# Join of two attention stages in finer stretches, plain scores with neighbouring queries, first loads from two queues

### What does this kernel compute?

```python
qg = x @ Wq; q, gate = qg[..., :256], qg[..., 256:]      # 8 heads of 32
k, v = x @ Wk, x @ Wv                                    # 2 key/value heads
scores = einsum(rope(q), rope(k)) / sqrt(32)             # per head 512 x 512
out = softmax(scores) @ v * silu(gate)
x1 = x = layernorm(x + out @ Wo)
for l in range(2):
    x = x + local_attention(shift(x) @ wqkv[l]) @ wo[l]  # windows of 64, l2 norms of q and k
    h = layernorm(shift(x)) @ w1[l] + b1[l]
    a, g = split(h)
    x = x + (a * gelu(g)) @ w2[l] + b2[l]
x = layernorm(x1 + x)
```

### What was edited?

Three parts. In `scores` the query tile is 128 neighbouring queries instead of every fourth, and the row of maxima is written by four transfers of 128 values (4 bytes per partition) instead of one (16 bytes per partition). At the start ScalarE issues the three loads of wq, wk and wv on its own queue and then runs a tanh on a constant; TensorE waits for ident alone, and for the other loads just before the pieces that use them; VectorE's wait for xtok moves to the end of its head. In the join every step of the windowed attention yields twice (SyncE once) instead of once at its end, and `drain` of each engine advances by other counts.

```diff
--- before.py
+++ after.py
@@ -95,9 +95,10 @@
 Early = namedtuple("Early", "load prepare")
 
 
-def advance(program):
-
-    next(program, None)
+def advance(program, stretches=1):
+
+    for _ in range(stretches):
+        next(program, None)
 
 
 def global_attention(nc, io, sems, memory, xtok, xs, ident):
@@ -168,6 +169,8 @@
     rstd = sb("a_rstd", [P, 2, TT])
     mhalf = sb("a_mhalf", [P, TT])
 
+    ident_in = sems.enter_context(nc.semaphore("ident_in"))
+    wqkv_in = sems.enter_context(nc.semaphore("wqkv_in"))
     consts_in = sems.enter_context(nc.semaphore("consts_in"))
     xtok_in = sems.enter_context(nc.semaphore("xtok_in"))
     consts_set = sems.enter_context(nc.semaphore("consts_set"))
@@ -180,7 +183,7 @@
     dup_ready = signal("dup_ready", 2)
     s_done = signal("s_done", 2 * H)
     max_ready = signal("max_ready", 2 * H)
-    mrow_in = signal("mrow_in", H, unit=16)
+    mrow_in = signal("mrow_in", H * TT, unit=16)
     st_done = signal("st_done", H * TT)
     exp_ready = signal("exp_ready", H * TT)
     pv_done = signal("pv_done", KV * TT)
@@ -213,10 +216,7 @@
             sp.sem_inc(s.sem, s.lead * s.per * s.unit)
         x_dram = io["x"].rearrange("b (t p) c -> b p t c", p=P)
         sp.dma_start(xstage[:], x_dram[0]).then_inc(x_loaded.sem, 16)
-        sp.dma_start(ident[:], io["ident"]).then_inc(consts_in, 16)
-        sp.dma_start(wqkv[:, 0:H * D], io["wq"][:, 0:H * D]).then_inc(consts_in, 16)
-        sp.dma_start(wqkv[:, H * D:NQK], io["wk"]).then_inc(consts_in, 16)
-        sp.dma_start(wqkv[:, NQK:NQKV], io["wv"]).then_inc(consts_in, 16)
+        sp.dma_start(ident[:], io["ident"]).then_inc(ident_in, 16)
         sp.dma_start(wgate[:], io["wq"][:, H * D:2 * H * D]).then_inc(consts_in, 16)
         sp.dma_start(rope[:], io["rope"].rearrange("(t p) a r -> p t a r", p=P)).then_inc(consts_in, 16)
         sp.dma_start(wo[:], io["wo"].rearrange("(g p) c -> p g c", p=P)).then_inc(consts_in, 16)
@@ -226,13 +226,14 @@
         def max_rows(n):
 
             for h in range(H):
-                sp.wait_ge(mrow_in.sem, mrow_in.at(n, h))
+                sp.wait_ge(mrow_in.sem, mrow_in.at(n, h * TT))
                 sp.sem_inc(passed, 1)
                 sp.wait_ge(st_done.sem, st_done.past(n, (h + 1) * TT))
                 sp.sem_inc(passed, 1)
-                sp.wait_ge(max_ready.sem, max_ready.at(n, 2 * h + 2))
-                sp.dma_start(qT[SPLIT:SPLIT + 1, h, :].bitcast(F32).rearrange("o (p t) -> o p t", t=TT),
-                             nmax[:, h:h + 1, :].bitcast(F32)).then_inc(mrow_in.sem, 16)
+                for t in range(TT):
+                    sp.wait_ge(max_ready.sem, max_ready.at(n, 2 * h + t // 2 + 1))
+                    sp.dma_start(qT[SPLIT:SPLIT + 1, h, t * P:(t + 1) * P].bitcast(F32).rearrange("o (p e) -> o p e", e=1),
+                                 nmax[:, h:h + 1, t:t + 1].bitcast(F32)).then_inc(mrow_in.sem, 16)
 
         with sp.Fori(0, B - 1) as m:
             sp.wait_ge(head_done.sem, head_done.at(m, 1))
@@ -242,7 +243,7 @@
         for _ in following_part:
             pass
 
-    CONSTS = 7 * 16
+    CONSTS = 3 * 16
     SETS = 5
 
     def gpsimd(pool, following_part, early):
@@ -310,10 +311,9 @@
             early.prepare(pool)
 
         def drain(n, p):
-            advance(following_part)
+            advance(following_part, 3)
             gated(n, 0)
-            advance(following_part)
-            advance(following_part)
+            advance(following_part, 4)
             gated(n, 1)
             advance(following_part)
             deviation(n)
@@ -323,8 +323,7 @@
         over_batches(pool, head, batch, drain)
 
     def tensor(pe, following_part):
-        pe.wait_ge(consts_in, CONSTS)
-        pe.wait_ge(consts_set, SETS)
+        pe.wait_ge(ident_in, 16)
 
         def piece(n, p, name, banks=(HEAD_BANK,)):
             kind, i = name
@@ -367,7 +366,7 @@
             if half == 0:
                 pe.wait_ge(head_read.sem, head_read.at(n, PIECE["turn", h] + 1))
             for t in range(2):
-                queries = qT[0:SPLIT, h, :].rearrange("d (p t) -> d t p", t=TT)[:, 2 * half + t]
+                queries = qT[0:SPLIT, h, (2 * half + t) * P:(2 * half + t + 1) * P]
                 last = pe.matmul(ps[:, S_BANK + t, :], queries, kT[p][0:SPLIT, h // G, :],
                                  start=True, stop=True)
             last.then_inc(s_done.sem, 1)
@@ -375,7 +374,7 @@
         def scores_t(n, p, h, *tiles):
 
             if tiles[0] == 0:
-                pe.wait_ge(mrow_in.sem, mrow_in.at(n, h + 1))
+                pe.wait_ge(mrow_in.sem, mrow_in.at(n, (h + 1) * TT))
             for t in tiles:
                 i = h * TT + t
                 pe.wait_ge(exp_ready.sem, exp_ready.at(n, i - NST + 1))
@@ -511,6 +510,11 @@
 
         def head(n, p):
             for name in first_pieces():
+                if name == ("qkv", 0):
+                    pe.wait_ge(wqkv_in, 3 * 16)
+                if name == ("gate", 0):
+                    pe.wait_ge(consts_in, CONSTS)
+                    pe.wait_ge(consts_set, SETS)
                 piece(n, p, name, FIRST_BANKS)
 
             pe.wait_ge(head_read.sem, head_read.at(n, len(first_pieces())))
@@ -526,17 +530,19 @@
             scores_t(n, p, 7, 2, 3)
             pe.wait_ge(max_ready.sem, max_ready.at(n, 2 * H))
             pe.wait_ge(outs_ready.sem, outs_ready.at(n, 1))
+            advance(following_part, 2)
+            weighted(n, p, 1, 0, HEAD_BANK)
+            weighted(n, p, 1, 1, HEAD_BANK)
+            pe.wait_ge(xs_ready.sem, xs_ready.at(n - 1, 2))
+            advance(following_part, 2)
+            weighted(n, p, 1, 2, HEAD_BANK)
+            weighted(n, p, 1, 3, HEAD_BANK)
+            pe.wait_ge(outs_ready.sem, outs_ready.at(n, 2 * KV))
+            advance(following_part, 2)
+            out_project(n, HEAD_BANK)
+            advance(following_part, 2)
+            turn_result(n, HEAD_BANK)
             advance(following_part)
-            for t in range(TT - 1):
-                weighted(n, p, 1, t, HEAD_BANK)
-            pe.wait_ge(xs_ready.sem, xs_ready.at(n - 1, 2))
-            advance(following_part)
-            weighted(n, p, 1, TT - 1, HEAD_BANK)
-            pe.wait_ge(outs_ready.sem, outs_ready.at(n, 2 * KV))
-            advance(following_part)
-            out_project(n, HEAD_BANK)
-            advance(following_part)
-            turn_result(n, HEAD_BANK)
             pe.wait_ge(xs_ready.sem, xs_ready.at(n, 2))
             for _ in following_part:
                 pass
@@ -663,28 +669,28 @@
             keep(n, 0, dens, DEN_BANK)
             exponentials(n, 7, 0, 1, 2, 3)
             keep(n, 0, outs, O_BANK)
-            advance(following_part)
-            advance(following_part)
+            advance(following_part, 4)
             keep(n, 1, dens, HEAD_BANK)
             keep(n, 1, outs, O_BANK)
-            advance(following_part)
-            advance(following_part)
+            advance(following_part, 5)
             keep_result(n, HEAD_BANK)
             for _ in following_part:
                 pass
 
-        act.wait_ge(consts_set, SETS)
+        act.dma_start(wqkv[:, 0:H * D], io["wq"][:, 0:H * D]).then_inc(wqkv_in, 16)
+        act.dma_start(wqkv[:, H * D:NQK], io["wk"]).then_inc(wqkv_in, 16)
+        act.dma_start(wqkv[:, NQK:NQKV], io["wv"]).then_inc(wqkv_in, 16)
+        act.wait_ge(consts_set, 1)
+        act.activation(tanh[:, 0:D], ones32[:], ACT.Tanh)
         over_batches(act, head, batch, drain)
 
     def vector(dve, following_part):
         dve.wait_ge(consts_in, CONSTS)
-        dve.wait_ge(xtok_in, 16)
-        dve.wait_ge(consts_set, SETS)
 
         def maxima(n, h, half):
             dve.wait_ge(s_done.sem, s_done.at(n, 2 * h + half + 1))
             if half == 0:
-                dve.wait_ge(mrow_in.sem, mrow_in.past(n, h + 1))
+                dve.wait_ge(mrow_in.sem, mrow_in.past(n, (h + 1) * TT))
             dve.tensor_reduce(nmax[:, h, 2 * half:2 * half + 2], ps[:, S_BANK:S_BANK + 2, :], AX_X,
                               ALU.max, negate=True).then_inc(max_ready.sem, 1)
 
@@ -817,6 +823,7 @@
             low_parts(n, p, split)
             for g in range(KV):
                 silu(n, p, g, FIRST_BANKS)
+            dve.wait_ge(xtok_in, 16)
 
         def drain(n, p):
             rden_chain = Chain(dve, rden_link, n, passed)
@@ -969,15 +975,17 @@
 
 
         for i in range(2 * TT):
-            step(l * B + i // TT, i // TT, i % TT, lambda lag, i=i: lag <= i)
+            for _ in step(l * B + i // TT, i // TT, i % TT, lambda lag, i=i: lag <= i):
+                if l == 0:
+                    yield
             between(i)
-            if l == 0:
-                yield
         with engine.Fori(0, B - 2) as m:
             for t in range(TT):
-                step(m + (l * B + 2), m + 2, t, lambda lag: True)
+                for _ in step(m + (l * B + 2), m + 2, t, lambda lag: True):
+                    pass
```

(3 more changed lines are left out.)

### Where does the old version spend its time?

One profiled execution on the slowest core, in us unless ns is written; L12 is line 12 of the kernel. 1 busy time (PEld: TensorE's weight loads), 2 busy tenths in 40 slices (PEclk: granted clock), 3 DMA queues, 4 the chain that ended last, 5 costly groups with the idle time before them and its releaser, 6 DMA issues.

```text
span 1192.1 us, 27955 instructions
## 1 busy us (share of the span) xinstructions
PE 1067.6 (90%) x8896; PEld 647.6 (54%) x8896; DVE 899.5 (75%) x1416; ACT 786.2 (66%) x2012; POOL 591.4 (50%) x541
## 2 busy tenths in 40 slices
PE   4799999999999996999999998996899999997995
PEld 3555454555545433666666665433566666666442
DVE  2557677676776547999999985655899999995785
ACT  2455565555655335999999985224899999996344
POOL 4001110111101137899999992115999999993222
PEclk8899999999999878999999999998999999998998
DMA  5000000000000001111111111001111111110001
GB/s 171 1 10 2 10 10 0 9 0 9 9 0 1 1 19 28 32 33 36 26 35 26 35 26 48 1 0 36 28 38 27 35 27 35 30 32 20 0 27 45
DMA packets 34418, 28.62 MB, mean 24 GB/s; under 512 B 13450, under 2 KB 24500, under 8 KB 34356
## 3 DMA queue, kind: packets, MB, share of 16 engines
q1 hardware_dynamic: 34356, 27.84, 9.6%
HBM read 8.82 MB, written 2.10 MB: 9 GB/s over the span
## 4 chain that ended last, share of the span: by engine, by line
PE 54%; issue 17%; DVE 15%; POOL 7%; ACT 4%; DMA 1%; DVEq 1%; POOLq 1%; SPq 0%; ACTq 0%
PE ps_a L371 6%; PE ps_b L1176 6%; PE ps_b L1324 5%; PE ps_a L392 5%; PE ps_a L395 4%; PE ps_a L382 4%; PE ps_b L1333 3%; PE ps_b L1246 3%; DVE b_ss L1511 3%; PE ps_a L358 3%; PE ps_b L1230 3%; PE ps_b L1271 3%; DVE a_nmax L688 3%; POOL b_qk L1111 3%; PE ps_a L349 2%
## 5 line engine op out<-in xcount | busy, mean ns | idle before, releaser
L1420 ACT ACTIVATE b_probs<-ps_b,b_bias,b_rn 128x128 f32<-128x128 f32 x512 | 226.7, 464 | 19.6 <-DVE b_bias L1525 19.6
L688 DVE TENSOR_REDUCE a_nmax<-ps_a 128x2 fp32r<-128x1024 f32 x128 | 155.2, 1212 | 108.4 <-PE ps_a L371 106.2
L575 ACT ACTIVATE a_probs<-ps_a 128x512 f32<-128x512 f32 x256 | 145.7, 600 | 121.4 <-PE ps_a L382 119.9
L1092 POOL TENSOR_TENSOR b_rn<-b_rn,b_mhalf 128x16 f32<-128x16 f32 x64 | 187.4, 2928 | 0.7 <-POOL b_rn L1087 0.7
L1537 DVE TENSOR_TENSOR b_probs<-b_probs,b_rden 128x512 f32<-128x512 f32 x128 | 146.1, 1181 | 2.2
L1176 PE MATMUL ps_b<-b_wqkv,b_hT 128*128 128x512 f32 x256 | 128.7, 627 | 5.4 <-DVE b_rs L1506 5.4
L1098 POOL TENSOR_TENSOR b_qk<-b_rc,b_rs 128x512 f32<-128x512 f32 x64 | 81.5, 1274 | 67.4 <-DVE b_rs L1506 66.4
L382 PE MATMUL ps_a<-a_qT,a_kT 97*128 97x512 f32 x256 | 110.1, 479 | 2.2 <-ACT a_probs L575 2.1
L371 PE MATMUL ps_a<-a_kT,a_qT 96*128 96x512 f32 x256 | 101.2, 478 | 10.7 <-DVE a_nmax L688 9.3
L1420 ACT ACTIVATION_READ_ACCUMULATOR b_probs<-ps_b,b_bias,b_rn 128x1 f32 x512 | 107.5, 210 | 0.0
L1104 POOL TENSOR_TENSOR b_qk<-b_rc,b_rs 128x512 f32<-128x512 f32 x64 | 107.1, 1673 | 0.0
(11 more groups left out here) (122 smaller groups left out, 2342.7 us busy)
## 6 DMA issues: line engine op xcount, KB each, us to landing
b_vmix<-b_v SPq DMA_DIRECT2D x128, 128.0 KB, 2.3
a_xstage<-in_x SPq DMA_DIRECT2D x8, 256.0 KB, 2.8
out_x<-xtok SPq DMA_DIRECT2D x8, 256.0 KB, 2.3
b_wqkv<-in_wqkv SPq DMA_DIRECT2D x2, 768.0 KB, 5.8
a_qT<-a_nmax SPq DMA_DIRECT2D x64, 2.0 KB, 1.9
c_w<-in_w SPq DMA_DIRECT2D x2, 341.0 KB
b_xpos<-in_xpos SPq DMA_DIRECT2D x1, 512.0 KB, 7.1
b_wo<-in_lwo SPq DMA_DIRECT2D x2, 256.0 KB, 5.9
```

Of the source, the lines that this page charges most:

```text
L575: act.activation(probs[:, h // G, h % G, t, :], ps[:, ST_BANK + i % NST, :], ACT.Exp, scale=SM_SCALE).then_inc(exp_ready.sem, 1)
L688: dve.tensor_reduce(nmax[:, h, 2 * half:2 * half + 2], ps[:, S_BANK:S_BANK + 2, :], AX_X, ALU.max, negate=True).then_inc(max_ready.sem, 1)
L1092: pool.tensor_tensor(rn[:, t, :], rn[:, t, :], mhalf[:], ALU.pow).then_inc(rn_link.sem, 1)
L1420: act.activation(probs[:, t % 2, e, :], ps[:, S_BANK + r, a * P:(a + 1) * P], ACT.Exp, scale=rn[:, t, h:h + 1], bias=bias[:, t % 2, e:e + ...
```

### How fast was the old version?

| what | before |
|---|---|
| time, median of 3 | 1192.46 us |
| the profiled execution | 1193.87 us, span 1192.1 us |
| busy share of the span | PE 90%, PEld 54%, DVE 75%, ACT 66%, POOL 50% |
| chain of waits by engine | PE 54%, issue 17%, DVE 15%, POOL 7%, ACT 4% |
| largest line of the chain | PE ps_a L371 (plain scores), 6% |
| granted TensorE clock, 60 to 358 us | 1.00 |
| granted TensorE clock, 417 to 447 and 447 to 477 us | 0.77 and 0.83 |
| PE, DVE, POOL busy in 447 to 477 us | 19.55, 21.81, 23.46 of 30 us |

### What did the forecast say?

The prediction put the first-stage loop, with TensorE nearly always occupied and VectorE's maxima waiting for plain scores, on the path. Gains of 10 + 4.5 + 6, about 20 us, gave 1172 us; range 1160 to 1185 us.

### Did it help?

Faster: a run takes 1.5% less time than it did.

The kernel after took 1174.11 us (median of 4, 1173.31 to 1174.83) against 1192.18 us for the kernel before in the same comparison (median of 4): ratio 0.9847, 95% interval 0.9825 to 0.9869, about 18 us less. The profiled execution of after has a span of 1173.0 us, 19.1 us less than before's 1192.1.

The account below looks back on a forecast made before the run.

Parts of the forecast that it names:

- 10 us in the first stage: First stage, plain scores: loading neighbouring queries takes about 189 ns, not 316; 128 pairs give 16 us, 10 counted.
- 4.5 us at the start: Start: transposes need only the first two loads, and the table loads during that wait; 3.2 + 1.3 us won.
- 6 us in the join: Join: normalised result goes ahead of a later tile, GpSimd's second-tile norm before the gating; 6 of 13 us won.
- the share on the path: First stage: of 16 us won on weight loads of 128 pairs, 10 were counted as lying on the path.
- the slack: First stage: no transposed score waited for the row; the last quarter's later landing should stay inside that spare time.
- the way to a slower kernel: First stage: extra issues and 4-byte packets delay the row, 0.4 us in 64 heads, 26 us, giving 1198; slower 0.03.
- The gating: Join: under the new order the multiplication by the gate itself comes some 2 us later.

### Why was the prediction right?

The forecast was 1172 us, from 10 us in the first stage, 4.5 us at the start and 6 us in the join; 1174.11 us was measured. The gain has three causes, and each was seen alone: with only the neighbouring queries, the main cause, the kernel took 0.78% less (9.3 us), with only the join's new order 0.56% less (6.7 us), with only the first loads 0.35% less (4.2 us). These add up to 20.2 us against 18.2 by the ratio of the whole change, which the widths of their intervals allow; by the medians it is 17.7 against 18.1 us. That the sum came within 2.1 us of the time is in part luck: the first stage gave 2.9 us less than counted, and some 1.5 us at the start and in the join came from elsewhere than the forecast said.

- **First stage: mechanism right, the size somewhat too high.** The forecast said that a weight load of every fourth query takes 0.127 us longer than one of neighbours, that only the first load of each of 128 pairs is exposed, and that 10 of the resulting 16 us lie on the path. The load fell from 316 to 189 ns and a pair that had waited for VectorE ends in 0.72 instead of 0.85 us. From first to last maximum the change won 7.1 us, the work of 56 exposed loads (7.1 / 0.127) and not of 79; with the neighbouring queries alone it was 8.8 us, 69 loads. The mis-sized term is the share on the path. The Trainium skill, page "SBUF — State Buffer", section "Door 1: The DMA port swizzle", says that consecutive accesses to the same 16-byte line run at full rate, that it takes at least two per line, and that each access to a new line pays. Every fourth float32 value is one per line, and the two durations agree with that.
- **The four transfers: harmless alone, but not inside the slack.** The forecast let the last quarter land within the time that the transposed scores had to spare, and gave as the way to a slower kernel a wait of 0.4 us in each of 64 heads. The four transfers alone gave a ratio of 1.0001, so that way is closed. But the transposed scores of the kernel after did wait for the row, 3.1 us in 5 places, where the kernel with neighbouring queries and one transfer waited 0.2 us once. What ended the idle time before the transposed scores, kernel after (us, times):

```profile
its engine sat idle before it (us, times) until:
  ACT a_probs L581: 25.3, 56
  issue: 23.8, 34
  DMA a_qT<-a_nmax: 3.1, 5
```

  From first to last maximum the kernel with neighbouring queries and one transfer took 379.1 us. The three kernels with neighbouring queries and four transfers took 380.8 us (after), 380.7 (VectorE's steps put back) and 381.8 (GpSimd's steps put back), with waits for the row of 3.1, 4.6 and 2.7 us. So the four transfers probably cost 1.6 to 2.7 us beside the faster scores; one trace without them does not prove it.
- **Start: mechanism right, 4.3 us alone of the 4.5 counted.** The transposes started at 5.08 instead of 8.28 us, and the table load of 1.28 us ran while the loads were under way; that is the forecast's sum of 4.5. The first maximum came 5.2 us earlier in the kernel after and 4.3 us earlier with the first loads alone. Of the 0.7 us by which the kernel after goes beyond the 4.5, 0.1 is the faster first pair of plain scores. The other 0.6 lie in two groups of matmuls that the change leaves alone: the eight projections behind the transposes took 5.10 instead of 5.49 us, the next twenty transposes 4.24 instead of 4.46. Such groups vary from execution to execution: the same eight projections took 4.37 us in the kernel with GpSimd's steps put back, and the three kernels with both this start and neighbouring queries reached the first maximum at 25.0, 26.2 and 26.7 us. So this rest is no gain of the change.
- **Join: right in size and in its main cause, with one pause overlooked.** The forecast said that the normalised result would go ahead of the next tile's work on VectorE, and counted 6 of 13 us of pauses as won, 4.92 us of TensorE and 8.15 us of GpSimd. The join fell from 66.3 to 59.7 us, and to 60.6 us with its new order alone; TensorE's pause for the result fell from 4.92 to 0.65 us. With VectorE's steps alone put back to one stretch each (one yield, at the end), in the kernel after, it took 68.1 us, the pause was 6.77 us and the time 1182.24 us; with GpSimd's alone put back, 61.8 us and 1175.29 us. TensorE's pause of 3.74 us for the scaled keys of the second tile, which the forecast did not count, went too and came back with GpSimd's steps; against it stands a new pause of 2.83 us for the keys of the third tile.
- **The gating: later, as forecast, but by less.** The forecast had the multiplication by the gate some 2 us later. With the join's new order alone it came 0.7 us later, 30.55 us after the last maximum against 29.89 (449.15 - 419.26). In the kernel after it came 1.2 us earlier, at 28.73 us (435.71 - 406.98). That is not the order's doing: there the weighted sums before it ended 2 us sooner, and their denominators were copied 22.45 us after the last maximum (429.43 - 406.98), against 24.49 both before (443.75 - 419.26) and with the new order alone (443.89 - 419.40). In the 15 us behind the last maximum TensorE's mean granted clock was 0.54 of the full speed in all four kernels with every fourth query, 0.68 with the neighbouring queries alone and 0.77 after. Windows of before, of the new order alone, of the neighbouring queries alone and of after (stretch and its length, busy us of PE, PEld, DVE, ACT, POOL, granted clock, DMA share, GB/s):

```profile
419.26:434.26 15.00, 14.11 (x42) 4.48 (x44) 7.16 (x7) 8.00 (x14) 2.60 (x5) 0.54 0.01 1
```

```profile
419.40:434.40 15.00, 14.11 (x42) 4.50 (x44) 7.15 (x7) 7.99 (x14) 2.60 (x5) 0.54 0.01 1
```

```profile
410.22:425.22 15.00, 13.83 (x50) 4.11 (x53) 7.66 (x8) 7.97 (x14) 2.60 (x5) 0.68 0.01 1
```

```profile
406.98:421.98 15.00, 13.60 (x60) 4.42 (x60) 8.34 (x9) 7.96 (x14) 2.82 (x6) 0.77 0.02 1
```

  This goes with the join of the neighbouring queries alone, which was 0.9 us shorter than before (65.4 against 66.3 us) in an unchanged order. Why the clock is higher there stays open.

### What carries over to other kernels?

Look at the weight load's duration as well as the matmul's: a slow load that stands first behind a wait is exposed, and reading neighbours costs only another order of the rows. Count such a gain by the loads that lie on the path; here about half of them did. Where two programs are interleaved, put what the next engine waits for ahead of work that nobody waits for yet, and move the producer and the consumer of a value together: GpSimd's half of the new order without VectorE's made the join longer than it had been (68.1 against 66.3 us). Read a part's share from a run of that part alone: here two stretches of the kernel after were some 0.8 and 0.9 us shorter than their own part made them.

### What was not expected?

- **An instruction that takes longer beside GpSimd.** The four instructions that normalise the result took 3.02 us in the join before, 3.56 us with VectorE's steps put back to one stretch each and 1.10 us after, with the same shape. Timeline of before:

```profile
465.23 3.02 DVE L755 TENSOR_SCALAR a_y<-a_y,a_mv,a_rstd 128x128 f32<-128x128 f32 x4
465.39 1.29 POOL L1098 TENSOR_TENSOR b_qk<-b_rc,b_rs 128x512 f32<-128x512 f32 x1
...
466.65 1.26 POOL L1104 TENSOR_TENSOR b_qk<-b_rc,b_rs 128x512 f32<-128x512 f32 x1
```

  Two of the four lasted 1286 and 1298 ns, the other two 338 and 335; the long ones ran while two GpSimd additions of 128x512 did. In the kernel after, GpSimd works on 128x16 and 128x128 values at that moment, and all four took 334 to 336 ns. With GpSimd's steps put back, an addition of 128x512 again ran beside them, one took 1293 ns and the four 2.12 us. So the 1.9 us between 3.02 and 1.10 are a part of the result's earlier arrival. The Trainium skill, page "SBUF — State Buffer", section "SBUF: two separate sides", says that GpSimd shares a pair of ports with VectorE instructions in a two-port mode or with two inputs in SBUF, and that whichever starts first holds the pair to its end. The long durations agree; the 335 ns beside GpSimd's 128x16 instruction of 2.92 us do not fit a lock of that length, and no run shows the mode.
- **A slower clock behind a pause, before and after.** In the join before, TensorE's four projections (b_wqkv, b_hT) behind the pause for the result took 3.22 us; the same group later in that join took 1.88 us. The mean granted clock of 465 to 480 us was 0.77 of the full speed, a mixture of the levels 2.4 and 1.2 GHz. The kernel after reaches the same work some 19 us earlier, and its clock from 446 to 461 us was 0.77 too. Windows of before, then of after:

```profile
465.00:480.00 15.00, 10.19 (x95) 6.41 (x96) 10.07 (x16) 8.74 (x27) 8.19 (x8) 0.77 0.01 1
```

```profile
446.00:461.00 15.00, 11.75 (x99) 7.12 (x100) 12.47 (x16) 10.50 (x35) 11.48 (x9) 0.77 0.00 1
```

  There the four projections behind the remaining wait of 2.83 us for GpSimd's scaled keys took 3.72 us. So the pauses became shorter, and the low clock behind them stayed.
- **The label on a wait.** With four times as many transfers the profile put 24.2 us of VectorE's waits down to them, in the kernel before with only the transfers changed, whose time did not change (ratio 1.0001).
